# Gating from PSUM on ScalarE, product on VectorE, and earlier second routing in a mixture-of-experts kernel

### What does this kernel compute?

```python
logits = jnp.einsum('bsh,he->bse', hidden_states, Wr) + br
topk_vals, topk_idx = jax.lax.top_k(logits, TOP_K)
router_scores = jax.nn.softmax(topk_vals, axis=-1)
gu = jnp.einsum('bsh,ehf->bsef', hidden_states, Wgu) + bgu
gu = jnp.minimum(gu, LIMIT)
gate = gu[..., :I]
up = jnp.maximum(gu[..., I:], -LIMIT)
glu = gate * jax.nn.sigmoid(gate * ALPHA)
activated = (up + 1.0) * glu
down = jnp.einsum('bsei,eih->bseh', activated, Wd) + bd
sel = jnp.take_along_axis(down, topk_idx[..., None], axis=2)
output = jnp.sum(sel * router_scores[..., None], axis=2)
```

### What was edited?

ScalarE applies silu straight from the gate bank in PSUM, with the bias (times ALPHA, made once) inside the activation; the limit is applied afterwards, as a minimum on the silu value. VectorE no longer evicts the gate, and does the product with the spread weights, which GpSimd did before. The lags of the stages are set anew; only the last unit's low part stays on VectorE. The second part's routing steps move two units sooner on every engine that has a part in them. Around the start of the expert stage the fifth tile's output projection goes ahead of the first router, and one weight split goes behind the first two gatings.

```diff
@@ -62,6 +63,7 @@
 STAGES = 4
 ATT_SCALE = 0.25
 ALPHA, LIMIT, EPS = 1.702, 7.0, 1e-5
+SILU_LIMIT = ALPHA * LIMIT / (1.0 + math.exp(-ALPHA * LIMIT))
 MASKED = -1e37
 
 
@@ -96,6 +98,7 @@
         ident_bf = sb(ctx, "ident_bf", [P, P], BF16)
         causal_bf = sb(ctx, "causal_bf", [P, SEQ], BF16)
         bu1 = sb(ctx, "bu1", [P, FT])
+        bg_scaled = sb(ctx, "bg_scaled", [P, FT])
         eps = sb(ctx, "eps", [P, 1])
         expert_ids = sb(ctx, "expert_ids", [P, EXPERTS])
         wr_sb = sb(ctx, "wr_sb", [P, 2, 2, EXPERTS], F32R)
@@ -173,7 +176,6 @@
         route_w = sb(ctx, "route_w", [EXPERTS, NMAX])
         route_dram = nc.dram_tensor("route_dram", (EXPERTS, NMAX), F32, kind="Internal").ap()
         GU_RING, RING = 7, 7
-        gate = sb(ctx, "gate", [P, GU_RING, NMAX])
         up = sb(ctx, "up", [P, GU_RING, NMAX])
         silu = sb(ctx, "silu", [P, RING, NMAX])
         spread = sb(ctx, "spread", [P, RING + SPREAD_MORE, NMAX])
@@ -224,8 +226,8 @@
         spread_ps, gate_ps, up_ps = sem("spread_ps"), sem("gate_ps"), sem("up_ps")
         route_w_done, route_out = sem("route_w_done"), sem("route_out")
         spread_in = [sem(f"spread_in{t}") for t in range(FT)]
-        spread_done, gate_done, up_done, silu_done = (
-            sem(n) for n in ("spread_done", "gate_done", "up_done", "silu_done"))
+        spread_done, up_done, silu_done, bg_done = (
+            sem(n) for n in ("spread_done", "up_done", "silu_done", "bg_done"))
         glu_done, hid_done, hid_lo_last = sem("glu_done"), sem("hid_done"), sem("hid_lo_last")
         half_gap_done = sem("half_gap_done")
         hid_hi_done, hid_lo_done, down_ps = sem("hid_hi_done"), sem("hid_lo_done"), sem("down_ps")
@@ -241,10 +243,10 @@
         UNITS = len(units)
 
 
-        SPREAD = (3, 3, (15, 17, 18))
-        HIDDEN = (4, 4, (15, 17, 19))
-        LO = (4, 4, (16, 18, 20))
-        DOWN = (6, 6, (18, 20, 22))
+        SPREAD = (3, 3, ())
+        HIDDEN = (4, 4, (14, 17, 20, 24))
+        LO = (4, 4, (14, 17, 20, 24))
+        DOWN = (7, 7, (12, 14, 17, 19, 21))
 
         def router_weights():
             return sm[:, COL["wr_a"][0]:COL["wr_b"][1]].rearrange("d (r e) -> d r e", r=2)
@@ -257,7 +259,7 @@
                 return min(UNITS, v + 1 - lag + sum(v >= c for c in sooner)) if v >= first else 0
             return range(upto(u - 1), upto(u))
 
-        LO_ON_DVE = 2
+        LO_ON_DVE = 1
         LAST_STEP = UNITS + DOWN[0] - len(DOWN[2])
         FIRST_PART_DOWN = next(u for u in range(LAST_STEP) if FT - 1 in due(u, DOWN))
 
@@ -438,19 +440,6 @@
                     pool.wait_ge(router, 5)
                 split_lo(k)
 
-            def weighted(u):
-                n = part_range(units[u][0])[1]
-                r = u % RING
-                pool.wait_ge(silu_done, u + 1)
-                if u < FT:
-                    pool.wait_ge(spread_done, u + 1)
-                else:
-                    pool.wait_ge(spread_in[u - FT], 16 * len(owners(u - FT)))
-                if u >= RING:
-                    pool.wait_ge(hid_done, u - RING + 1)
-                pool.tensor_tensor(glu[:, r, 0:n], silu[:, r, 0:n], spread[:, spread_slot(u), 0:n], ALU.mult)\
-                    .then_inc(glu_done, 1)
-
             def hidden_lo(u):
                 n = part_range(units[u][0])[1]
                 r = u % RING
@@ -461,8 +450,6 @@
                                    ALU.subtract).then_inc(hid_lo_done, 1)
 
             for u in range(LAST_STEP):
-                for v in due(u, SPREAD):
-                    weighted(v)
                 for v in due(u, LO):
                     if v < UNITS - LO_ON_DVE:
                         hidden_lo(v)
@@ -522,6 +509,7 @@
             act.activation(wr_sb[:, :, 0], router_weights(), ACT.Copy).then_inc(const_hi_done, 1)
             act.activation(bd_hi[:], col("bd"), ACT.Copy).then_inc(const_hi_done, 1)
             act.activation(bu1[:], col("bu"), ACT.Copy, bias=1.0).then_inc(bu1_done, 1)
+            act.activation(bg_scaled[:], col("bg"), ACT.Copy, scale=ALPHA).then_inc(bg_done, 1)
             act.wait_ge(wv_in, 16)
             act.activation(wv_hi[:], wv_raw[:], ACT.Copy).then_inc(wv_hi_done, 1)
             act.activation(ident_bf[:], col("ident"), ACT.Copy).then_inc(const_done, 1)
@@ -598,11 +586,24 @@
                     deviations(2)
             split_hi_piece(PIECES - 2)
             deviations(3)
-            split_hi_piece(PIECES - 1)
             deviations(4)
             act.activation(warm[:], eps[:], ACT.Silu).then_inc(warm_done, 1)
+            def gating(u):
+
+                part, t = units[u]
+                n = part_range(part)[1]
+                act.wait_ge(gate_ps, u + 1)
+                if u == 0:
+                    act.wait_ge(bg_done, 1)
+                if u >= RING:
+                    act.wait_ge(glu_done, u - RING + 1)
+                act.activation(silu[:, u % RING, 0:n], bank[GATE_BANK[u % 2]][:, 0:n], ACT.Silu,
+                               bias=bg_scaled[:, t:t + 1], scale=ALPHA).then_inc(silu_done, 1)
+
+            gating(0)
             shares(0)
-
+            gating(1)
+            split_hi_piece(PIECES - 1)
 
             def hidden_hi(u):
                 n = part_range(units[u][0])[1]
@@ -613,14 +614,8 @@
                 act.activation(hid_hi[:, r, 0:n], hid[:, r, 0:n], ACT.Copy).then_inc(hid_hi_done, 1)
 
             for u in range(LAST_STEP):
-                if u < UNITS:
-                    part, t = units[u]
-                    n = part_range(part)[1]
-                    act.wait_ge(gate_done, u + 1)
-                    if u >= RING:
-                        act.wait_ge(glu_done, u - RING + 1)
-                    act.activation(silu[:, u % RING, 0:n], gate[:, u % GU_RING, 0:n], ACT.Silu, scale=ALPHA)\
-                        .then_inc(silu_done, 1)
+                if 1 < u < UNITS:
+                    gating(u)
                 if u == 2:
                     route_rounded(0)
                 for v in due(u, SPREAD):
@@ -635,14 +630,14 @@
                         .then_inc(spread_done, 1)
                 for v in due(u, HIDDEN):
                     hidden_hi(v)
-                if u == 12:
+                if u == 10:
                     route_rounded(1)
                 if u == FIRST_PART_DOWN + 3:
                     act.wait_ge(mv2_done, 2)
                     act.activation(std[:, 0:2], mv[:, 0:2, 1], ACT.Sqrt, bias=eps[:]).then_inc(std2_done, 1)
                 if u == 3:
                     h1_rounded(1)
-                if u == 10:
+                if u == 8:
                     shares(1)
             act.wait_ge(mv2_done, TILES)
             act.activation(std[:, 2:TILES], mv[:, 2:TILES, 1], ACT.Sqrt, bias=eps[:]).then_inc(std2_done, 1)
@@ -882,23 +877,31 @@
                     .then_inc(route_lo_done, 1)
 
 
-            def gates(u):
+            def ups(u):
                 part, t = units[u]
                 if u == 0:
                     dve.wait_ge(bu1_done, 1)
                 n = part_range(part)[1]
-                r = u % GU_RING
-                dve.wait_ge(gate_ps, u + 1)
-                if u >= GU_RING:
-                    dve.wait_ge(silu_done, u - GU_RING + 1)
-                dve.tensor_scalar(gate[:, r, 0:n], bank[GATE_BANK[u % 2]][:, 0:n],
-                                  sm[:, COL["bg"][0] + t:COL["bg"][0] + t + 1], LIMIT, ALU.add, ALU.min)\
-                    .then_inc(gate_done, 1)
                 dve.wait_ge(up_ps, u + 1)
                 if u >= GU_RING:
                     dve.wait_ge(hid_done, u - GU_RING + 1)
-                dve.tensor_scalar(up[:, r, 0:n], bank[UP_BANK[u % 2]][:, 0:n], bu1[:, t:t + 1], LIMIT + 1.0,
+                dve.tensor_scalar(up[:, u % GU_RING, 0:n], bank[UP_BANK[u % 2]][:, 0:n], bu1[:, t:t + 1], LIMIT + 1.0,
                                   ALU.add, ALU.min).then_inc(up_done, 1)
+
+            def weighted(u):
+
+                n = part_range(units[u][0])[1]
+                r = u % RING
+                dve.wait_ge(silu_done, u + 1)
+                if u < FT:
+                    dve.wait_ge(spread_done, u + 1)
+                else:
+                    dve.wait_ge(spread_in[u - FT], 16 * len(owners(u - FT)))
+                if u >= RING:
+                    dve.wait_ge(hid_done, u - RING + 1)
+                dve.scalar_tensor_tensor(out=glu[:, r, 0:n], in0=silu[:, r, 0:n], scalar=SILU_LIMIT,
+                                         in1=spread[:, spread_slot(u), 0:n], op0=ALU.min, op1=ALU.mult)\
+                    .then_inc(glu_done, 1)
 
             def hidden(u):
 
@@ -964,35 +967,37 @@
             h1_rests(0)
             norm_apply(2)
             norm_stats(3)
-            choose(0, [0])
             norm_apply(3)
-            choose(0, [1])
             norm_stats(4)
-            choose(0, [2])
-            gates(0)
+            choose(0, [0, 1, 2])
+            ups(0)
             norm_apply(4)
             choose(0, [3, 4])
```

(35 more changed lines are left out.)

### What does the profiler show before the change?

The page is one execution under the profiler, slowest core; times in us unless marked ns, Lnnn a source line. Parts: engine busy times, 40 slices in busy tenths (PEclk is TensorE's granted clock), DMA queues, the critical chain, the costliest instruction groups (busy, mean ns, idle before and its releaser), DMA issues.

```text
span 126.0 us, 2709 instructions
## 1 busy us (share of the span) xinstructions
PE 113.2 (90%) x943; PEld 106.2 (84%) x943; DVE 97.6 (77%) x244; ACT 69.8 (55%) x158; POOL 87.5 (69%) x93
## 2 busy tenths in 40 slices
PE   6779789999999998999999899969999699999830
PEld 2379689999999987889989899959999699999730
DVE  6559898979977387667989966996799769679661
ACT  4396637827566666755756654537444343871540
POOL 8799947992999857925505967655799998857300
PEclk9999999999999999769999999999999999999996
DMA  3999940025155443000000000000458400000102
GB/s 79 358 404 424 392 155 5 0 41 190 23 176 149 117 120 99 15 0 5 0 0 3 0 8 0 0 0 9 100 141 266 149 0 8 0 3 0 62 0 82
DMA packets 6061, 11.28 MB, mean 90 GB/s; under 512 B 712, under 2 KB 3232, under 8 KB 6048
## 3 DMA queue, kind: packets, MB, share of 16 engines
q1 hardware_dynamic: 6048, 11.12, 27.5%
HBM read 10.65 MB, written 0.47 MB: 88 GB/s over the span
## 4 chain that ended last, share of the span: by engine, by line
PE 48%; DVE 15%; DMA 10%; issue 7%; POOL 6%; SPq 6%; ACT 4%; DVEq 1%; POOLq 0%
PE bank L1198 10%; PE bank L1244 7%; PE bank L1060 7%; PE bank L1113 6%; DMA sel_raw<-sel 6%; PE bank L1097 5%; PE bank L1138 3%; POOL hid_lo L460 3%; DMA spread<-route_dram 3%; POOL glu L451 2%; SPq L332 2%; PE bank L1124 2%; DVE up L900 2%; DVE hid L912 2%; SPq L354 2%
## 5 line engine op out<-in xcount | busy, mean ns | idle before, releaser
L451 POOL TENSOR_TENSOR glu<-silu,spread 128x256 f32<-128x256 f32 (+1 forms) x24 | 22.1, 925 | 14.7 <-ACT spread L633 7.1
L417 POOL TENSOR_TENSOR experts_lo<-stage,experts_hi 128x704 fp32r<-128x704 f32 x12 | 20.2, 1685 | 4.2 <-ACT experts_hi L542 3.2
L460 POOL TENSOR_TENSOR hid_lo<-hid,hid_hi 128x256 fp32r<-128x256 f32 (+1 forms) x22 | 18.8, 861 | 1.7 <-ACT hid_hi L613 1.7
L613 ACT ACTIVATE hid_hi<-hid 128x256 fp32r<-128x256 f32 (+1 forms) x24 | 10.8, 451 | 15.9 <-DVE hid L912 15.8
L622 ACT ACTIVATE silu<-gate 128x256 f32<-128x256 f32 (+1 forms) x24 | 10.8, 449 | 12.3 <-DVE gate L894 12.3
L912 DVE SCALAR_TENSOR_TENSOR hid<-up,glu 128x256 f32<-128x256 f32 (+1 forms) x24 | 16.4, 690 | 1.2 <-POOL glu L451 1.2
L894 DVE TENSOR_SCALAR gate<-bank,sm 128x256 f32<-128x256 f32 (+1 forms) x24 | 12.5, 520 | 5.9 <-PE bank L1198 5.8
L1244 PE MATMUL bank<-experts_hi,hid_hi 128*128 128x192 f32 (+1 forms) x60 | 16.3, 272 | 0.6 <-DVE hid_lo L921 0.6
L1244 PE MATMUL bank<-experts_hi,hid_lo 128*128 128x192 f32 (+1 forms) x60 | 16.2, 270 | 0.0
L1244 PE MATMUL bank<-experts_lo,hid_hi 128*128 128x192 f32 (+1 forms) x60 | 16.1, 269 | 0.0
L1198 PE MATMUL bank<-h_ahi,experts_hi 128*128 128x256 f32 (+1 forms) x48 | 14.9, 310 | 0.0
(11 more groups left out here) (168 smaller groups left out, 335.9 us busy)
## 6 DMA issues: line engine op xcount, KB each, us to landing
stage<-w_experts SPq DMA_DIRECT2D x12, 352.0 KB, 3.2
x_raw<-x_t SPq DMA_DIRECT2D x6, 296.0 KB, 5.1
spread<-route_dram SPq DMA_DIRECT2D x8, 168.0 KB, 4.1
sel_raw<-sel SPq DMA_DIRECT2D x1, 768.0 KB, 7.6
spread<-route_dram SPq DMA_DIRECT2D x8, 84.0 KB, 3.9
we_raw<-w_emb SPq DMA_DIRECT2D x1, 480.0 KB, 4.4
wqk_raw<-w_qk SPq DMA_DIRECT2D x1, 384.0 KB, 6.1
out<-result SPq DMA_DIRECT2D x2, 192.0 KB, 2.0
```

The lines of the kernel that those rows point to most:

```text
L417: pool.tensor_tensor(experts_lo[:, lot, cols], stage[:, k % STAGES, :], experts_hi[:, lot, cols].bitcast(F32), ALU.subtract).then_inc(spli ...
L451: pool.tensor_tensor(glu[:, r, 0:n], silu[:, r, 0:n], spread[:, spread_slot(u), 0:n], ALU.mult)\
L460: pool.tensor_tensor(hid_lo[:, r, 0:n], hid[:, r, 0:n], hid_hi[:, r, 0:n].bitcast(F32), ALU.subtract).then_inc(hid_lo_done, 1)
L613: act.activation(hid_hi[:, r, 0:n], hid[:, r, 0:n], ACT.Copy).then_inc(hid_hi_done, 1)
```

### What were the times without the change?

| | before |
|---|---|
| median of 3 runs | 127.66 us (126.4 to 128.02) |
| profiled execution, own time | 127.78 us |
| its span in the profile | 126.0 us |
| mean granted TensorE clock | 0.978 |
| TensorE busy | 113.2 us (90%) |
| VectorE busy | 97.6 us (77%) |
| GpSimd busy | 87.5 us (69%) |
| ScalarE busy | 69.8 us (55%) |

### What happened to the run time?

New time over old: 0.9642, so faster.

| | before | after |
|---|---|---|
| median | 127.71 us (126.37 to 130.44, 10 runs) | 123.17 us (121.98 to 124.44, 10 runs) |
| ratio | | 0.9642, 95% interval 0.9579 to 0.9705 |
| profiled execution, own time | 127.78 us | 122.52 us |
| its span | 126.0 us | 120.7 us |
| mean granted TensorE clock | 0.978 | 0.994 |

The change is faster by 3.6%. The two profiled executions differ by more than the medians do, because nearly every kernel of this case has executions at two mean granted clocks (about 0.99, and 0.98 or a little less), 0.8 to 1.9 us apart, and the profile before is one of the lower clock, the profile after one of the higher.

A forecast was written before the change was run, and what follows sets the result against it. TensorE, 90% busy, was taken as the bound, with 3.4 us of waits to win from. Gains of 2.1 and 0.2 us, put at 2.2 us, less 0.1 us for new waits, gave 127.66 - 2.1 = 125.6 us, range 123.7 to 127.3.

The forecast's parts named there:

- TensorE is the bottleneck and only its waits can be won: Expert stage: TensorE is 90% busy, no matmul is removed, so only its 3.4 us of waits from 50 us on can go.
- VectorE can take the product: VectorE, 77% busy, swaps 0.56 us gate evictions for 0.87 us products: some 0.3 us more per unit of about 2.5 us.
- The hope that with GpSimd quieter VectorE's instructions come near 0.49 us: VectorE in the expert stage: with GpSimd quieter, instructions should be nearer the 0.49 us that one takes in the tail.
- The tile sum's wait of 1.0 us goes since the route and its row broadcasts come sooner: Head of second part's down products: earlier broadcasts stop products lagging, removing most of TensorE's 1.0 us wait.
- the 0.5 us for the first remainder: TensorE's 0.5 us wait for a remainder: most of it goes once row broadcasts land sooner and products no longer lag.
- The wait for the second route goes since the route is chosen two units sooner: Second part's routing: choosing the route two units sooner removes most of TensorE's 1.0 us wait for it.
- Of 3.4 us of waits 2.2 us are won, less 0.1 us: TensorE's waits from 50 us on: 2.2 us won in all, less 0.1 us for new waits, giving 125.6 us.
- Its parts, 2.1 and 0.2 us: 2.1 of 2.5 us from second route, tile sum and a remainder; 0.2 of 0.6 us on the last unit's path.
- 2.5 us of new waits: Slower case: two table loads and VectorE's longer queue hold up banks and products, giving 128.2 us; no chance of its own.
- the 0.29 us for the first route: TensorE's wait for the first route, counted as 0.3 us among the 3.4 us; no gain named for it.
- all 0.6 us of the last units: Last unit's path: loses the hop through GpSimd, has one unit less of down products as cover; 0.2 of 0.6 us won.
- Table loads on ScalarE as the way to slower: Late units: ScalarE's square root brings two 1.28 us table loads while it frees gate banks; 128.2 us, no chance of its own.

### Why was the prediction wrong: the waits were rightly counted, their causes and cost were not?

The main cause of the measured gain is that two moves were made together: silu straight from PSUM on ScalarE, and the product with the route weights from GpSimd to VectorE. With these alone the kernel took 122.79 us against 126.82 us (ratio 0.9696, interval 0.9617 to 0.9775), and the expert stage fell from 62.39 to 58.85 us; the whole change brings it to 58.33 us. Neither half does it: with silu straight from PSUM alone the ratio was 0.9983 (0.9928 to 1.0038), with the product alone on VectorE 1.0646 (1.0524 to 1.0767).

The forecast was 125.6 us with a range from 123.7 to 127.3 us, and faster by over 2% was given 0.33; it came out at 123.17 us, below the range.

- **TensorE is the bottleneck and only its waits can be won: held.** The matmuls are the same 943, and TensorE's waits in the expert stage fell from 3.28 us (six stops, by the idle times of the timeline) to 0.32 us (one). The stage gained more than that idle, as said below.
- **VectorE can take the product: held, for the right reason only in part.** It is full to 5.9 of 6 us in two stretches of the changed kernel and TensorE waits for it nowhere. A product of 336 columns takes it 0.61 us on average, less than the 0.87 us that it was priced at; GpSimd took 1.05 us. The hope that with GpSimd quieter VectorE's instructions come near 0.49 us was not met as a whole: hid on 336 columns went from 0.87 to 0.75 us, on 256 columns from 0.51 to 0.64 us, and all 24 of them from 16.4 to 16.7 us of busy time. In the kernel after each hid well above 0.51 us overlaps a remainder on GpSimd.
- **The tile sum's wait of 1.0 us goes since the route and its row broadcasts come sooner, and with it the 0.5 us for the first remainder (the low part of hid, made by GpSimd): failed for the larger part.** This is the step that got the mechanism wrong. With the route alone two units sooner, the first remainder's wait did go, but the tile sum's stayed at 0.96 us and the kernel gained 1.2% (ratio 0.9883, 0.9787 to 0.9978). The sum stood behind VectorE's hid, hid behind a product on GpSimd, and that behind two remainders of 1 us each. Moving the gating and the product, with the route left late, removed it.
- **The wait for the second route goes since the route is chosen two units sooner: right that it goes, too narrow on why.** With the sooner route alone it went from 0.95 to 0.18 us, with the two engine moves alone to 0.19 us. The two overlap, so putting the route back late in the changed kernel cost only 0.37 us of the expert stage (0.9 us by the executions at like clock).
- **Of 3.4 us of waits 2.2 us are won, less 0.1 us: the mis-sized term.** (Its parts, 2.1 and 0.2 us, add up to 2.3 us; and 2.5 us of new waits on top of 125.6 us make 128.1 us, not 128.2.) All six waits of the expert stage went, the 0.29 us for the first route and all 0.6 us of the last units included, and a new one of 0.32 us came: 2.96 us less idle where 2.1 us was forecast. On top, the idle that the profile shows is less than a stop costs: the expert stage became 4.06 us shorter, 1.10 us more than the idle explains, or 0.22 us for each of the five stops saved. With the two engine moves alone it was 3.54 us shorter for 2.53 us less idle and four stops fewer, 0.25 us each. The lines of before below show one part of it: matmuls start 0.15 us apart while each is 0.32 us long, so idle counted from the end of the last one leaves out 0.17 us. From start to start the stop for the route took 1.27 us, which is 1.12 us beyond the usual 0.15 us, where 0.95 us of idle is shown. That this makes up the whole difference is worked out, not tested.
- **Table loads on ScalarE as the way to slower: did not come.** The kernel before has both loads too, at 108.49 and 110.10 us. In the changed kernel they lie at 100.79 and 102.40 us, with the gating of the gate bank right behind the second, and TensorE waits for neither. A unit takes TensorE 2.5 us and there are two gate banks; that this is what gives ScalarE the room is a reading, not tested. The Trainium skill, "ScalarE: Activation LUTs", section "What ACT_TABLE_LOAD costs", gives 1283 ns for a load, and the 1.28 us here agree. It adds about 1380 ns of drain to a switch. The trace does not agree with that: here each load starts 0.02 or 0.03 us after the activation ahead of it ends, and the activation behind it starts 0.01 us after the load ends, so a switch cost 1.3 us.
- **The clock was left out.** At like clock the gain is 4.3 us, so this is not where the forecast failed. It is why the two profiled spans are 5.3 us apart and not 4.3: the one before has 0.72 granted at 50 to 55 us and the one after 1.00, and the first gate matmul starts at 58.73 and 57.52 us.

The stop for the second route in the kernel before, on TensorE:

```profile
82.80 0.31 PE L1198 MATMUL bank<-h_bst,experts_hi 128*128 128x336 f32 x1
82.95 0.32 PE L1198 MATMUL bank<-h_bst,experts_lo 128*128 128x336 f32 x1
84.22 0.49 PE L1206 MATMUL bank<-sm,route 128*8 128x128 f32 x3 [0.95 <-DVE route L874]
```

ScalarE in the late units of the kernel after:

```profile
100.28 0.48 ACT L614 ACTIVATE hid_hi<-hid 128x336 fp32r<-128x336 f32 x1 [0.22 <-DVE hid L915]
100.79 1.28 ACT L637 ACT_TABLE_LOAD   x1
102.08 0.30 ACT L637 ACTIVATE std<-mv,eps 128x2 f32<-128x2 f32 x1
102.40 1.28 ACT L600 ACT_TABLE_LOAD   x1
103.69 0.54 ACT L600 ACTIVATE silu<-bank,bg_scaled 128x336 f32<-128x336 f32 x1
```

The rest of the change, new lags and order at the head, is worth little here: with the old lags the expert stage was 58.17 us, and with the two engine moves alone the executions at a clock near 0.99 took 122.59 to 122.79 us, against 121.98 to 122.67 us for the whole. The head was not tried by itself, and neither was the order of VectorE's program, in which hid goes ahead of the evictions whenever the product is on VectorE.

### What carries over to other kernels?

A wait is put down to the engine that ended last; before pricing it, follow that engine's own queue one step further. Here "waits for VectorE's tile sum" was a wait for GpSimd, and the table of busy time by stretches pointed there, with GpSimd 6.00 of 6 us busy at 94 to 100 us. When an engine is full and its work must go to a second one that is nearly full, free the second in the same change: the gating alone measured no difference and the product alone lost 6.5%, in part to a lower clock (5.3% at like clock). And price a stop of a pipelined TensorE from the start of the matmul ahead of it to the start of the one behind it, less the usual distance of two starts.

### What did the runs show of the hardware?

- VectorE's instructions with two operands in SBUF stretch beside GpSimd, and its evictions from PSUM do not. On 336 columns in the kernel before, hid took 0.49 to 1.23 us, and each gate and up eviction 0.55 to 0.57 us, with GpSimd busy beside it or not. Which of the two starts first decides. The hid that started at 98.59 us, within GpSimd's second product, ended 0.37 us after that product (two of them, 2.08 us from 97.35 us). In the kernel after, the four hids that began within one remainder (at 89.22, 91.07, 96.73 and 101.31 us) took 0.93 to 1.10 us and ended 0.36 or 0.37 us after it. The one at 95.05 us began 0.14 us ahead of a remainder and took 0.51 us, as long as with GpSimd idle. The Trainium skill, "SBUF — State Buffer", section "SBUF: two separate sides", has the two engines lock a shared port pair for a whole instruction, whichever starts first, when VectorE has two SBUF inputs and GpSimd reads SBUF; the trace agrees with that. Kernel after:

```profile
90.74 1.07 POOL L449 TENSOR_TENSOR hid_lo<-hid,hid_hi 128x336 fp32r<-128x336 f32 x1 [0.96 <-ACT hid_hi L614]
...
95.05 0.51 DVE L915 SCALAR_TENSOR_TENSOR hid<-up,glu 128x336 f32<-128x336 f32 x1
...
95.19 2.27 POOL L449 TENSOR_TENSOR hid_lo<-hid,hid_hi 128x336 fp32r<-128x336 f32 x2 [1.51 <-ACT hid_hi L614]
```

- The granted clock fell from full to half speed (2.4 to 1.2 GHz) near 52 us in the profile before: 0.55 at 52 to 54 us and 0.60 at 54 to 56 us, with 0.50 at 53 to 55 us. In the profile after it did not, although TensorE ran the same program up to there, with the same two waits for probs (0.55 and 0.17 us) just ahead. The two mean clocks occur with every kernel timed here except the slowest (the product alone on VectorE), whose executions all lay at 0.973 or below. What decides between them stays open.
